# Two more weight places for experts 1 and 2, a changed number of casts per pair of heads, and x laid out by blocks

**Profile.** The page is one execution under the profiler, slowest core; times in us unless marked ns, Lnnn a source line. Parts: engine busy times, 40 slices in busy tenths (PEclk is TensorE's granted clock), DMA queues, the critical chain, the costliest instruction groups (busy, mean ns, idle before and its releaser), DMA issues.

```text
span 2905.8 us, 45337 instructions; the slowest of 8 cores (2883.7 to 2905.8 us)
## 1 busy us (share of the span) xinstructions
PE 2309.9 (79%) x14050; PEld 1268.7 (44%) x14050; DVE 929.7 (32%) x1566; ACT 973.5 (34%) x1385; POOL 269.7 (9%) x432
## 2 busy tenths in 40 slices
PE   1999979999985888469969997676867677797785
PEld 0444423333221222134434686554655555575563
DVE  5666645765653565325201121010101101000000
ACT  1333358988875787212111101111111111111110
POOL 0000000000000000000201100010100000013322
PEclk8999989999987998789989999788788878899887
DMA  9477569999999999974787797889888988889996
GB/s 139 64 109 109 80 76 117 111 113 114 113 117 122 113 115 111 151 179 136 116 140 138 169 229 146 161 157 190 148 174 163 173 163 165 179 295 317 320 323 224
DMA packets 113475, 456.21 MB, mean 157 GB/s; under 512 B 13712, under 2 KB 68624, under 8 KB 79888
## 3 DMA queue, kind: packets, MB, share of 16 engines
q0 software_dynamic: 65056, 380.18, 78.1%
q1 hardware_dynamic: 48208, 73.12, 7.9%
HBM read 676.62 MB, written 140.53 MB: 281 GB/s over the span
## 4 chain that ended last, share of the span: by engine, by line
DMA 48%; PE 40%; issue 5%; another core or an unknown queue 3%; POOL 2%; ACT 2%; DVE 1%; POOLq 0%; ACTq 0%; DVEq 0%; SPq 0%
DMA cast_dram<-wdn_l 18%; DMA places<-wgu_l 17%; PE ps_w L511 15%; PE ps_w L776 13%; DMA places<-cast_dram 4%; DMA cast_dram<-wgu_l 4%; PE ps_v L511 4%; PE ps_k L511 2%; POOL yg L416 2%; DMA wqslab<-wq_l 1%; DMA xrow<-xln_dram,slot_sb 1%; PE ps_ssq L511 1%; DMA xown<-xbt 1%; PE ps_sum L511 1%
## 5 line engine op out<-in xcount | busy, mean ns | idle before, releaser
L776 PE MATMUL ps_w<-places,xsT 128*128 x3840 | 562.6, 302 | 217.8 <-DMA places<-wgu_l 196.8
L877 ACT ACTIVATE pslot<-ps_sc,consts_sb 128x1024 bf16<-128x1024 f32 (+15 forms) x768 | 617.6, 854 | 151.9 <-PE ps_sc L511 136.6
L776 PEld LDWEIGHTS ps_w<-places,xsT 128*128 128x128 bf16 x3840 | 406.2, 106 | 355.2 <-issue 247.2
L956 ACT ACTIVATE sl<-ps_w,slot_sb 128x128 f32<-128x128 f32 x240 | 88.2, 367 | 766.5 <-PE ps_w L776 766.5
L1212 DVE SCALAR_TENSOR_TENSOR h<-ps_w,slot_sb,sl 128x128 bf16<-128x128 f32 x240 | 84.1, 351 | 716.4 <-ACT sl L956 716.4
L776 PE MATMUL ps_w<-places,hT 128*128 x1920 | 260.0, 290 | 64.0 <-issue 30.5
L511 PE MATMUL ps_sc<-qslot,k_sb 64*128 64x512 bf16 (+15 forms) x1536 | 258.3, 330 | 28.5 <-ACT pslot L877 23.0
L511 PE MATMUL ps_ca<-pslot,v_sb 128*128 128x512 bf16 (+15 forms) x768 | 249.0, 328 | 27.0 <-DVE pslot L1097 24.8
L511 PE MATMUL ps_q<-xown,wqslab 128*128 128x512 bf16 x512 | 201.4, 404 | 65.1 <-DMA wqslab<-wq_l 54.1
L776 PEld LDWEIGHTS ps_w<-places,hT 128*128 128x128 bf16 x1920 | 197.9, 103 | 126.0 <-issue 79.4
L511 PE MATMUL ps_cb<-pslot,v_sb 128*128 128x512 bf16 (+15 forms) x768 | 242.7, 320 | 0.0
(11 more groups left out here) (131 smaller groups left out, 2046.9 us busy)
## 6 DMA issues: line engine op xcount, KB each, us to landing
places<-wgu_l POOLq DMA_DIRECT2D x101, 1024.0 KB, 25.6
places<-cast_dram POOLq DMA_DIRECT2D x91, 1024.0 KB, 20.6
cast_dram<-wdn_l POOLq DMA_DIRECT2D x64, 1024.0 KB, 19.4
cast_dram<-wgu_l POOLq DMA_DIRECT2D x27, 1024.0 KB, 18.9
places<-sgu_l POOLq DMA_DIRECT2D x16, 1024.0 KB, 23.3
yc_dram<-yst SPq DMA_DIRECT2D x24, 640.0 KB, 21.8
xown<-xbt POOLq DMA_DIRECT2D x5, 2048.0 KB, 24.0
wqslab<-wq_l POOLq DMA_DIRECT2D x16, 512.0 KB, 21.3
```

Of the source, the lines that this page charges most:

```text
L776: t = e.add_instruction(mybir.InstMatmult(name=e.bass.get_next_instruction_name(), ins=[w, x], outs=[out], start_tensor_calc=c == 0, stop_ ...
L877: e.activation(m.pslot[n_ex % NP].rearrange("p (h q) -> p h q", h=2)[:, :, lo:512], m.ps_sc[n_ex % 2].rearrange("p (h q) -> p h q", h=2)[: ...
L956: e.activation(m.sl[n % 4], m.ps_w[n % 4][:, 0:128], AF.Silu, scale=score[:, 2 * b + 1:2 * b + 2]).then_inc(S["es"], 1)
```

**Starting point.**

| | before |
|---|---|
| median of 3 runs | 2893.04 us (2882.21 to 2931.3) |
| the profiled execution's own time | 2907.35 us |
| its span (slowest core) | 2905.8 us |
| spans of the 8 cores | 2883.7 to 2905.8 us |
| mean granted clock of the two dies | 0.895 and 0.898 |
| TensorE matmul busy | 2309.9 us (79%) |
| ScalarE busy | 973.5 us (34%) |
| VectorE busy | 929.7 us (32%) |
| HBM read and written | 676.62 MB and 140.53 MB |

**Computes.**

```python
# x: (2, 4096, 2048) f32; 32 query heads, 8 key/value heads of 64
x = x + attention(layernorm(x), Wq, Wk, Wv, Wo)          # causal, RoPE
z = layernorm(x)
logits = z @ router_w                                     # 8 experts
expert_idx = argmax(logits, axis=-1)                      # one expert a token
score = sigmoid(max(logits, axis=-1))
for e in range(8):                                        # every expert: gate, up, down 2048 x 2048
    xe = where(expert_idx == e, z * score, 0)
    h = silu(xe @ gate_w[e]) * (xe @ up_w[e])
    out += where(expert_idx == e, h @ down_w[e], 0)
shared = silu(z @ shared_gate_w) * (z @ shared_up_w) @ shared_down_w
x = x + out + shared
```

**Modification.** The number of casts beside the pairs becomes `[5, 4] * 7 + [2, 0]` where it was five for each of 15 pairs and three for the last. Beside the shared expert there are seven casts where there were five, and six new ones are issued in gate and up rounds 9 to 14. In all there are 86 casts where there were 91, so 22 of the 128 gate and up loads have a bf16 source where 27 had. Experts 1 and 2 get a second place each, for odd rounds up to 9, which lies over the memory of the features `hT`; `hT` is now laid out from the top down. The loads of the next round for the experts whose place changes (0, 1 and 2) are issued at the end of the round before. The first loads into the second places wait for all four of the shared expert's result buffers, where that of expert 0 waited for two. The transposed x is laid out by the host so that a partition's share of a block is one run of 32 KB where it was 16 runs of 2 KB. The load of `wv_sb` is issued behind that of the second x block, where it stood ahead of it. The registers with the places of the blocks are read at the first use.

```diff
 CAST_KEYS = {3: 1, 4: 2, 5: 1, 6: 2, 7: 1, 8: 1}
-CAST_PAIR = 5
-CAST_LAST = 3
-CAST_SHARED = (1, 4, 7, 10, 13)
-N_CAST = sum(CAST_KEYS.values()) + CAST_PAIR * (NPAIR - 1) + CAST_LAST + len(CAST_SHARED)
+CAST_PAIR = [5, 4] * 7 + [2, 0]
+CAST_SHARED = (2, 4, 6, 8, 10, 12, 14)
+CAST_ROUND = range(9, NC1 - 1)
+N_BEFORE = sum(CAST_KEYS.values()) + sum(CAST_PAIR) + len(CAST_SHARED)
+N_CAST = N_BEFORE + len(CAST_ROUND)
...
+TWO = 9
+
+
+def place_of(cc, ex):
+
+    other = cc % 2 == 1 and (ex == 0 or ex <= 2 and cc <= TWO)
+    return 8 + ex if other else ex
+
+
+def loads_to(cc, ex):
+
+    p = place_of(cc, ex)
+    return (3 if p < 8 else 0) + sum(place_of(k, ex) == p for k in range(cc + 1))
+
+
+def round_before(cc, ex):
+
+    last = [k for k in range(cc) if place_of(k, ex) == place_of(cc, ex)]
+    return last[-1] if last else None
...
-        self.d_xbt = din("xbt", [D, T], F32)
-        self.d_xot = din("xot", [D, NT], F32)
+        self.d_xbt = din("xbt", [NBLK, 128, NDC * BT], F32)
+        self.d_xot = din("xot", [2, 128, NDC * BT], F32)
...
+        self.places = at("places", [128, 11 * 4096], BF16, R0)
...
-        self.hT = [at(f"hT{c}", [128, NSL], BF16, R1 + 8 * KB + 2 * NSL * c if c < NC1 - 1 else W8 + 3 * KB)
+        self.hT = [at(f"hT{c}", [128, NSL], BF16, R1 + 8 * KB + 2 * NSL * (NC1 - 2 - c) if c < NC1 - 1 else W8 + 3 * KB)
...
     for n in range(NBLK + 2):
         if n == 1:
             e.dma_start(out=m.wk_sb.rearrange("p (c m) -> p c m", c=NDC), in_=m.d_wk).then_inc(S["wk"], 16)
+        if n >= 3:
+
+            e.wait_ge(S["vp"], 4 * (n - 2))
+        src = m.d_xbt[n] if n < NBLK else m.d_xot[n - NBLK]
+        e.dma_start(out=m.xring[(n + 1) % 3], in_=src).then_inc(S[f"x{(n + 1) % 3}"], 16)
+        if n == 1:
             e.dma_start(out=m.wv_sb.rearrange("p (c m) -> p c m", c=NDC), in_=m.d_wv).then_inc(S["wv"], 16)
-        if n >= 3:
-
-            e.wait_ge(S["vp"], 4 * (n - 2))
-        src = m.d_xbt[:, n * BT:(n + 1) * BT] if n < NBLK else m.d_xot[:, (n - NBLK) * BT:(n - NBLK + 1) * BT]
-        e.dma_start(out=m.xring[(n + 1) % 3].rearrange("p (c t) -> p c t", c=NDC),
-                    in_=src.rearrange("(c p) t -> p c t", p=128)).then_inc(S[f"x{(n + 1) % 3}"], 16)
         for j in range(CAST_KEYS.get(n, 0)):
             cast()
...
-    def casts_beside(pair, count):
-
-        for j in range(count):
+    def casts_beside(pair):
+
+        for j in range(CAST_PAIR[pair]):
             e.wait_ge(S["sc"], 48 * pair + 8 * j + 1)
             cast()
 
@@ -302,14 +323,13 @@
 
             load_wo(e, m, S, 3, 10, NDC, "wo4")
         if pair >= 2:
-            casts_beside(pair - 2, CAST_PAIR)
-    casts_beside(NPAIR - 2, CAST_PAIR)
+            casts_beside(pair - 2)
+    casts_beside(NPAIR - 2)
 
     e.wait_ge(S["qp"], 2 * NPAIR - 1)
     load_wo(e, m, S, 0, 0, NDC, "wo0")
     e.wait_ge(S["qp"], 2 * NPAIR)
     load_wo(e, m, S, 1, 0, NDC, "wo1")
-    casts_beside(NPAIR - 1, CAST_LAST)
 
     e.wait_ge(S["cs"], 2 * NPAIR)
     load_wo(e, m, S, 3, 0, 10, "wo3")
@@ -365,35 +385,43 @@
         rows(b)
 
 
-    e.wait_ge(S["cast0"], 16 * ((N_CAST + 1) // 2))
-    e.wait_ge(S["cast1"], 16 * (N_CAST // 2))
+    e.wait_ge(S["cast0"], 16 * ((N_BEFORE + 1) // 2))
+    e.wait_ge(S["cast1"], 16 * (N_BEFORE // 2))
     def load(cc, ex):
 
         if cc == 0:
             e.wait_ge(S["dmm"], 8 * (ex + 1))
-        elif ex == 0 and cc == 1:
-
-            for j in range(2):
+        elif round_before(cc, ex) is None:
+
+            for j in range(NU):
                 e.wait_ge(S[f"us{j}"], 64)
-        elif ex == 0:
-            e.wait_ge(S["bk"], NSB * (cc - 2) + 8)
         else:
-            e.wait_ge(S["bk"], NSB * (cc - 1) + ex + 8)
+            e.wait_ge(S["bk"], NSB * round_before(cc, ex) + ex + 8)
         if (cc, ex) in CAST_AT:
             src = m.d_cast[CAST_AT[cc, ex]]
         else:
             src = m.d_wgu[ex, cc] if cc < NC1 else m.d_wdn[ex, cc - NC1]
-        p = 8 if ex == 0 and cc % 2 == 1 else ex
+        p = place_of(cc, ex)
         e.dma_start(out=m.ring[p], in_=src).then_inc(S[f"rg{p}"], 16)
 
-    load(0, 0)
+    for ex in range(3):
+        load(0, ex)
     for cc in range(NC1 + NC2):
-        for ex in range(1, NE):
-            load(cc, ex)
+        for ex in range(NE):
+
+            if ex >= 3 or cc >= 1 and place_of(cc, ex) == place_of(cc - 1, ex):
+                load(cc, ex)
             if ex == 3 and cc > NC1 + 1:
                 gather_rows(e, m, S, cc - NC1 - 2)
-        if cc + 1 < NC1 + NC2:
-            load(cc + 1, 0)
+        if cc + 1 == NC1:
+
+            e.wait_ge(S["cast0"], 16 * ((N_CAST + 1) // 2))
+            e.wait_ge(S["cast1"], 16 * (N_CAST // 2))
+        for ex in range(3):
+            if cc + 1 < NC1 + NC2 and place_of(cc, ex) != place_of(cc + 1, ex):
+                load(cc + 1, ex)
+        if cc in CAST_ROUND:
+            cast()
...
-    place = []
-    for b in range(NSB):
-        r = e.alloc_register(f"place{b}")
-        e.reg_load(r, m.eblk[0:1, b:b + 1])
-        place.append(r)
-
+    place = [e.alloc_register(f"place{b}") for b in range(NSB)]
 
     at = e.alloc_register("step_at")
     whole = e.lower_ap(m.places[:, 0:256])
 
 
-    odd = []
-    for b in range(NE):
-        r = e.alloc_register(f"odd{b}")
-        e.reg_load(r, m.eblk[0:1, 16 + b:17 + b])
-        odd.append(r)
+    odd = [e.alloc_register(f"odd{b}") for b in range(10)]
 
     def block(n, b, rows):
 
-        e.reg_mov(at, odd[b] if (n // NSB) % 2 == 1 and b < NE else place[b])
+        e.reg_mov(at, odd[b] if (n // NSB) % 2 == 1 and b < 10 else place[b])
...
-                if b == 0 and cc % 2 == 1:
-                    e.wait_ge(S["rg8"], 16 * (cc // 2 + 1))
-                elif b == 0:
-                    e.wait_ge(S["rg0"], 16 * (4 + cc // 2))
-                else:
-                    e.wait_ge(S[f"rg{b}"], 16 * (4 + cc))
+                e.wait_ge(S[f"rg{place_of(cc, b)}"], 16 * loads_to(cc, b))
+            if cc == 0:
+                e.reg_load(place[b], m.eblk[0:1, b:b + 1])
+                if b >= 5:
+                    e.reg_load(odd[b - 5], m.eblk[0:1, 11 + b:12 + b])
+            if cc == TWO + 1 and b >= 5:
+
+                e.reg_load(odd[b - 5], m.eblk[0:1, 21 + b:22 + b])
...
-        xbt = np.ascontiguousarray(x[b].T)
-        xot = np.ascontiguousarray(x[b, jj::4, :].T)
+        xbt = np.ascontiguousarray(x[b].T.reshape(16, 128, NBLK, BT).transpose(2, 1, 0, 3)).reshape(NBLK, 128, -1)
+        xot = np.ascontiguousarray(x[b, jj::4, :].T.reshape(16, 128, 2, BT).transpose(2, 1, 0, 3)).reshape(2, 128, -1)
```

More of the change, by code:

```diff
@@ L133, in __init__ @@
         self.idx = r5("idx", [128, 8], I32)
-        self.eblk = r5("eblk", [128, 24], I32)
+        self.eblk = r5("eblk", [128, 36], I32)
         self.ones_w = r5("ones_w", [128, 128], BF16)
@@ L191, in __init__ @@
         self.sl8 = at("sl8", [128, 8], F32, SM + 1408)
-        self.ebf = at("ebf", [128, 24], F32, SM + 1472)
-        self.places = at("places", [128, 9 * 4096], BF16, R0)
+        self.ebf = at("ebf", [128, 36], F32, SM + 1472)
+        self.places = at("places", [128, 11 * 4096], BF16, R0)
         self.places_at = R0
-        self.ring = [self.places[:, 4096 * p:4096 * (p + 1)] for p in range(9)]
+        self.ring = [self.places[:, 4096 * p:4096 * (p + 1)] for p in range(11)]
         self.hsT = at("hsT", [128, NC1 * NT], BF16, R3)
@@ L274, in gp_program @@
             e.dma_start(out=m.wk_sb.rearrange("p (c m) -> p c m", c=NDC), in_=m.d_wk).then_inc(S["wk"], 16)
-            e.dma_start(out=m.wv_sb.rearrange("p (c m) -> p c m", c=NDC), in_=m.d_wv).then_inc(S["wv"], 16)
         if n >= 3:
             e.wait_ge(S["vp"], 4 * (n - 2))
-        src = m.d_xbt[:, n * BT:(n + 1) * BT] if n < NBLK else m.d_xot[:, (n - NBLK) * BT:(n - NBLK + 1) * BT]
-        e.dma_start(out=m.xring[(n + 1) % 3].rearrange("p (c t) -> p c t", c=NDC),
-                    in_=src.rearrange("(c p) t -> p c t", p=128)).then_inc(S[f"x{(n + 1) % 3}"], 16)
+        src = m.d_xbt[n] if n < NBLK else m.d_xot[n - NBLK]
+        e.dma_start(out=m.xring[(n + 1) % 3], in_=src).then_inc(S[f"x{(n + 1) % 3}"], 16)
+        if n == 1:
+            e.dma_start(out=m.wv_sb.rearrange("p (c m) -> p c m", c=NDC), in_=m.d_wv).then_inc(S["wv"], 16)
         for j in range(CAST_KEYS.get(n, 0)):
@@ L748, in pe_program @@
     e.wait_ge(S["eb"], 1)
-    place = []
-    for b in range(NSB):
-        r = e.alloc_register(f"place{b}")
-        e.reg_load(r, m.eblk[0:1, b:b + 1])
-        place.append(r)
+    place = [e.alloc_register(f"place{b}") for b in range(NSB)]
     at = e.alloc_register("step_at")
     whole = e.lower_ap(m.places[:, 0:256])
-    odd = []
-    for b in range(NE):
-        r = e.alloc_register(f"odd{b}")
-        e.reg_load(r, m.eblk[0:1, 16 + b:17 + b])
-        odd.append(r)
+    odd = [e.alloc_register(f"odd{b}") for b in range(10)]
     def block(n, b, rows):
```

(11 more changed lines are left out.)

**Outcome.** Run time went down by 4.3%.

| | before | after |
|---|---|---|
| median | 2893.58 us of 4 runs (2882.21 to 2931.3) | 2767.57 us of 4 runs (2757.65 to 2813.14) |
| ratio after / before | | 0.9568, 95% interval 0.9522 to 0.9614 |
| the profiled execution | 2907.35 us | 2757.65 us |
| spans of the 8 cores | 2883.7 to 2905.8 us | 2730.8 to 2756.1 us |
| granted clock of the cores | 0.888 to 0.902 | 0.913 to 0.925 |

Faster by 4.3%. In some executions of any of these kernels the cores of one die are granted a lower clock and take some per cent longer, as here the one of 2813.14 us (0.889 to 0.894 on cores 0 to 3, 0.917 to 0.921 on the others); they are in the medians and ranges, not in the ratios, and a time called undisturbed is of an execution without this.

The account below looks back on a forecast made before the run. Where the change acts, transfers were taken to bound the kernel, with TensorE waiting for them. The sum was 2893 - 80 (attention and projection) - 18 (start) - 20 (gate and up) = 2775 us, range 2715 to 2835 us.

Parts of the forecast that it names:

- The main cause: Attention and projection: thirteen fewer casts take about 126 us of transfer away, against 115.6 us of TensorE waits; -80 us.
- The term that was too small: Attention: of the 54.1 us that TensorE waits for query weights, 25 us were expected to stay.
- The term that was too large: Start: `wv_sb` leaves the second x block's way, one of four equal transfers; -18 us of the 25.8 us wait.
- Gate and up: Gate and up rounds: -50 us from more loads in flight, 10 and 20 us given back; net -20 us.
- The two extra places: First ten gate and up rounds: two loads more in flight recover most of 7 us idle a round; -50 us.
- The six casts in rounds 9 to 14: Gate and up rounds 9 to 14: six casts beside them give 20 us back.
- The five loads more from float32: Gate and up: five loads more from float32, perhaps 2 us each of rate, give 10 us back.
- The strongest way to slower: Query and projection waits stay, 63 casts filling the queue; rounds grow 66 us: 2960 us; slower by over 2% has 0.02.

**Why the prediction was right, and which terms were off.**

The forecast was 2775 us (2715 to 2835); the kernel took 2767.57 us, against 2893.58 us before, a ratio of 0.9568 (0.9522 to 0.9614). The side, the size and the main cause were right. That the time came within 8 us is partly luck: by stages attention and projection gave 39 us more than forecast and the start 16 us less, and inside the gate and up rounds terms that were too small met gains that were not foreseen.

**The main cause: thirteen fewer casts beside attention, and none in the way of the projection's weights.** The forecast read that the transfers were full in attention (share 1.00) while TensorE was not, that a cast costs 9.7 us of them, and that five casts with the load of one pair's query weights leave nothing over. It put the gain at 80 us. TensorE's waits for query weights went from 54.1 to 0 us and for the projection's weights from 61.5 to 11.4 us, and attention and projection together became 118.8 us shorter. With the old numbers of casts beside attention put back into the changed kernel (and none left beside the later stages), the waits were 52.6 and 59.3 us, and the two stages 108.8 us longer; the kernel took 2840.81 us. With the same 65 casts as the changed kernel, set as five beside 13 pairs and then none, the query wait was 44.5 us and the other 11.5 us: the rate and the empty end each do their own part.

**The term that was too small.** The forecast left 25 us of the wait for query weights: none was left on the slowest core, at most 3.9 us on any. Five and four by turns stay below what a pair can carry, and fives do not, since they brought 44.5 us of wait back; where between them the limit lies is not measured. The rest, 118.8 less 104.2 us of waits, is about 15 us of faster matmuls: those of queries, scores, contexts and projection were busy 16.4 us less in all for the same work (the page's groups: 201.4 to 196.9, 258.3 to 254.6, 249.0 to 247.0, 242.7 to 240.0, 117.8 to 114.3 us). In the median of the eight cores TensorE was busy 810.9 us in these two stages before, 793.5 after, and 809.3 with the old casts back. The clock granted to it in 600 to 1000 us rose from 0.90 to 0.98 of the upper level, 2.4 GHz, once the idle stretches were gone; with the old casts back it was 0.92. An idle stretch is paid for twice here.

**The term that was too large.** The start was to give 18 us, by loading the value weights behind the second x block. The first query matmul came 2.4 us earlier. The second x block did come 26 us earlier (45.6 us against 72.1), but VectorE then waited 28.7 us for the sine table, a load of 128 KB issued by SyncE at 5.8 us that landed 65.4 us later; before, no load of this table took over 14.8 us. With x in runs of 2 KB again and the new order kept, the value matmuls began at 82.6 us (before 93.8, changed 91.3). So the order is worth 11 us and the layout took back 9. With the tables issued first, the rotation matrix came at 47.5 us instead and only 4 us were won, since TensorE's first matmul waits for it: it is the third load of SyncE's queue and those behind it that stand back while GpSimd's large loads with long runs are under way, whichever they are.

The Trainium skill (DMA: Bandwidth & Descriptors, section Queues, rings and completion order) says that each transfer engine takes its queues in turn, a whole packet at a time. By that rule longer runs make a small load on another queue wait longer for each of its turns, and the direction of these numbers agrees. With the old layout put back the profile counts 19,200 packets more, 1,920 for each of ten x loads: 2,048 of 1 KB a load where the long runs give 128 of 16 KB. What the trace shows beyond that rule is one small load coming through with each large one: the five small loads ahead of the tables landed at 19.8, 32.5, 45.5, 58.1 and 70.7 us, GpSimd's five loads of 2 MB each 0.1 to 0.2 us sooner, and the tables within 2 us of the last. Why a small load should wait for a whole large one is not shown here. So the step that the forecast of the start left out is this queue: it looked at the wait for x alone, and not at the tables that VectorE needs next.

**Gate and up: -20 forecast, -21.9 measured, and partly by luck.** The two extra places were to fill the idle transfers of the first ten rounds: -50 us. Rounds 1 to 9 went from 50.6 to 44.9 us, 51 us in all, and with the two places taken away they took 50.2 us. The six casts in rounds 9 to 14 were to cost 20 us: rounds 10 to 15 went from 50.6 to 54.2 us, 22 us in all, and back to 50.6 us without those casts. The five loads more from float32 were to cost 10 us, 2 us each. It was more: of rounds 2 to 9, those with one bf16 load took about 3 us more than those with two (52.5 against 49.7 us before, 46.8 against 43.4 after), by which an estimate for the five is 15 us. And the forecast had nothing for round 0, which took 41.5 us against 32.6: 25 register loads now stand in it, and ten more of them, in the run without the two places, made it 45.1 us, so 0.36 us each. Against these stand gains that it did not have either. Behind the longer round 0, round 1 was 6.0 us shorter than before even with the old places, and round 10 was 3.4 us shorter with the new places and no casts beside it. The gap ahead of round 0 shrank from 8.2 to 1.6 us, but the shared expert's stage, in which it counts, came out no shorter, with seven casts beside it for five.

**The strongest way to slower** (the waits in attention stay, the rounds grow by 66 us) needed the queue still to be full with 63 casts in 14 pairs. The transfers are full, a share of 1.00 as before, but TensorE no longer waits for them.

Not settled: 10 of the 118.8 us of attention and projection, which did not come back with the old casts. The 4.9 us less in the down rounds, where nothing was changed, is within what they differ between cores (306.6 to 317.2 us after the change). The timed gain, 126.0 us, is smaller than the sum of the stages, 148 us, because the profiled execution of before was 13.8 us above its median and that of the changed kernel 9.9 us below.

**What to carry to other kernels.**

Copying ahead beside another stage is priced by the slack of that stage: with the casts moved back, each of 13 casts cost 8.4 us beside attention (108.8 us), where the transfers were full and a cast takes 9.7 us of them; each of 7 beside the shared expert cost 2.2 us (15.7 us), and each of 6 beside the rounds 3.6 us. Spacing counts as much as number: the same 65 casts beside attention, as fives and then none in place of fives and fours by turns, made it 50.9 us longer. Full transfers are no loss in themselves; look at who waits behind them, and leave them empty where the next stage's first weights must land. When the first transfers are speeded up, look which small table the next engine will then wait for, before the gain is counted. Register loads in a matmul loop are not free either: here 0.36 us each.

**What the runs showed of the hardware that was not expected.**

- A load of 128 KB by SyncE took 65.4 us to land beside 10 MB (as written) of float32 to bf16 loads by GpSimd whose x parts had runs of 32 KB, and at most 14.8 us where those runs had 2 KB (both on the slowest core). With the long runs SyncE's loads came one with each of GpSimd's loads of 2 MB, at 19.8, 32.5, 45.5, 58.1 and 70.7 us, whether they had 8 or 32 KB. Moved ahead of the constants the table was in time, and a 32 KB load issued at 2.95 us landed near 47 us instead.
- A register load by TensorE's program between blocks of matmuls cost 0.36 us: a round took 32.6 us with none, 41.5 with 25, 45.1 with 35.
- Loads that narrow float32 to bf16 made rounds that the transfers bound longer, by about 3 us for each load of 1 MB (as written) in the place of one from bf16: 52.5 against 49.7 us before, 46.8 against 43.4 after, in rounds 2 to 9. The float32 ones took 25.6 us to land, those from bf16 16.1 to 20.6.
- With eleven places the same rounds moved 186 GB/s at a share of 1.01 where they had moved 168 at 0.87, and with nine again 168 at 0.88: the share of busy transfer engines was here a good measure of what more loads in flight could win (51 us of 455).
